# A decoder layer with float32r attention: stacked rows made by 0/1 patterns from one projection of queries and keys, and the last attention unit in paired score banks

## The chip, the cores and the metric

One core of a Trainium2 chip runs the whole layer in one launch. The metric is the device time of that launch in microseconds, lower is better. Engines are named as in the profile: PE (TensorE, and PEld for its weight loads), DVE (VectorE), ACT (ScalarE), POOL (GpSimd), SP (SyncE).

## The reference

`x` has 1024 rows of 128 channels, `ctx` has 6404 rows of 128. All is float32.

```python
def attn(x):                                   # 16 heads of 8 channels
    q, k, v = split_heads(x @ qkv_w + qkv_b)
    a = softmax(einsum('bnhd,bmhd->bhnm', q, k) * 8 ** -0.5)
    return merge(einsum('bhnm,bmhd->bnhd', a, v)) @ proj_w + proj_b
def crossed(x):                                # 6404 gated "hidden" columns, all three weights are ctx
    x1 = x @ ctx.T
    return (gelu_tanh(x1) * x1) @ ctx
x = layernorm(x + attn(x))
x = layernorm(x + crossed(x))
x = layernorm(x + experts(x))                  # router over 8 experts, 2 taken, each 128 -> 256 -> 128 with silu
```

## The kernel before

Work is laid out by hand: each engine has its own instruction list, and the lists meet only through semaphores. PE, ACT, DVE and POOL each run their list in order. Queries are cut into two halves of 512 columns (`halves`), heads into four groups of four (`NG`, `GH`); a unit is one half with one group, so there are 8 units (`UNITS`). A unit has 8 steps (`KB`), one for each block of 128 keys; 64 steps in all (`STEPS`).

**Stacks.** `q_st` and `k_st` hold, for a group and a half, 4 heads x 32 rows (`ROWS`): each head's 8 channels stand there as high and low float32r parts, the rows of one side matched to those of the other so that one product over 32 rows gives the float32 score; the first of the four row blocks carries the row maximum in `q_st` and ones in `k_st`. There are 16 stacks to build. `build(b)` (L757) is one float32 product of `w_rep` (the weights with each head's columns repeated, made by DVE at L1101) with the turned input `x_T`; ACT adds the bias into `full` (L597); `part_stack` on DVE (the first two, L1115 and L1116) or POOL (the rest, L457 and L459) splits off the high part. The bias is brought into the stacked form by four small products (L892) and DVE at L1106.

**Maxima.** For each unit 16 tiles (`UT`) of two heads give the row maxima: PE makes 128x1024 of scores in a pair of banks (L819, or L816 for the first unit, which uses `k_head`, keys of one head with all other rows zero, made by ACT at L636), DVE reduces them (L1126). `split_max` (POOL, L484) and `turn_maxima` (PE, L828 and L831) put them into `q_st`. The first 20 tiles run ahead of the steps, the others two to a step up to step 53. Jobs for DVE (`vec_slot`) alternate between bank pairs 0-1 and 2-3.

**Steps.** PE makes the four score tiles (L850), ACT the exponentials (L652, banks 4 to 6, from step 56 also bank 1), PE the sums with the values (L864, two halves of 256 columns per step, for the step before) into bank 7. Two steps into the next unit its sums are turned (L839) and divided by DVE (L1143, L1147).

**Between.** Score tiles also carry other work, by the tables PROLOGUE (between the first 20 maxima tiles) and IN_STEPS (after the second score tile of a step): builds, the values (L773), and 13 chunks of the transposed context (L786, copied by ACT at L608, split by POOL at L492 and L494). The context is also split in rows by POOL (`split_rows`, L501 and L503) from unit 4 on. From step 56 (`PROJ`) the attended rows of the first half are turned (L722), projected (L880), normalised (DVE L1156, L1167, POOL L466) and at step 62 turned again into `x1`.

**Crossed part.** 102 blocks `k`: three products (L945 to L947), ACT gelu (L682), DVE `hid` (L1302), ACT high part (L666), DVE or POOL (odd k, L560) low part, and four blocks later three products into the sum (L958 to L960). It starts when all context columns and rows are split. The experts follow (L1032 to L1047).

The opening has filler products: `WIDE_WARM_UP` (L745) and `keep_busy` (L755), 256 columns of float32, two passes each.

Of the kernel before, what the change touches and what calls it, by code (L numbers as in the profile page):

```python
# [43 lines left out]
MAX_STEPS = STEPS - UT // 2  # L44

# [10 lines left out]
FIRST_BUILDS = 3  # L56
BUILDS = 4 * NG
FULLS = 4
SPLIT_AT = UT + 2
WIDE_WARM_UP, FIRST_FILL = 4, 4  # L60


PROJ = (56, 9)
# [31 lines left out]
def builds_by_pool(b):  # L95

    return b - 1
# [19 lines left out]
def tiles_before_step(n):  # L117
# [4 lines left out]
    return FIRST_BUILDS + early + later + splits + GH * n  # L122


def turned_maxima_tile(u):

    if u == 0:
        return FIRST_BUILDS + sum(1 for t in range(SPLIT_AT) if between_max_tiles(t))
    return tiles_before_step(KB * u) - GH // 2 - 1


def context_tile(c):

    for t in range(UT + LEAD):
        if between_max_tiles(t) == ("context", c):
            return FIRST_BUILDS + sum(1 for s in range(t) if between_max_tiles(s)) + (t >= SPLIT_AT)
    for n in range(STEPS):
        if between_scores(n) == ("context", c):
            return tiles_before_step(n) + GH // 2


def values_tile(n):

    for t in range(UT + LEAD):
        if between_max_tiles(t) == ("values", n):
            return FIRST_BUILDS + sum(1 for s in range(t) if between_max_tiles(s)) + (t >= SPLIT_AT)


def build_tile(b):

    if b < FIRST_BUILDS:
        return b
    for t in range(UT + LEAD):
        if between_max_tiles(t) == ("build", b):
            return FIRST_BUILDS + sum(1 for s in range(t) if between_max_tiles(s)) + (t >= SPLIT_AT)
    for n in range(STEPS):
        if between_scores(n) == ("build", b):
# [1284 lines left out]
```

## Time and profile before

| | |
|---|---|
| three runs | 449.69, 450.47, 450.75 us, median 450.47 |
| profiled execution | 450.1 us, of which span 448.4 |
| PE / DVE / ACT / POOL busy | 430.1 / 342.9 / 313.6 / 162.7 us |
| opening, to the first scores | 36.0 us |
| 64 steps | 36.0 to 205.4 us |
| crossed part and experts | from 205.4 us |
| mean granted TensorE clock | 0.994 |

The span is from the first instruction to the last. PE is busy nearly everywhere, but products are pipelined and their ends modelled, so that number cannot say how near PE is to its limit. The stages differ in which engine has work waiting, and have to be read one by one.

### The profile page before, as it was taken

To read this page: it belongs to the slowest core of one execution; us is meant where nothing else is said; L and a number is where in the kernel's file an instruction comes from. 1 tells how busy PE (TensorE), PEld (TensorE's weight loads), DVE (VectorE), ACT (ScalarE), POOL (GpSimd) and SP (SyncE) were. 2 spreads that over 40 slices of the span, in tenths; PEclk is the share of its full clock that TensorE was granted. 3 is DMA by queue.
4 is the path that set the end of the run, shared out by engine and by line. 5 is a ranking of instruction groups with operands and counts; after the bars stand their busy time and mean duration, and the time that the engine had idled before them with its cause. 6 is when DMAs were issued, how large, how long until landed. Compare 5 with 4: busy or idle time off the path is not lost.

```text
span 448.4 us, 7776 instructions
## 1 busy us (share of the span) xinstructions
PE 430.1 (96%) x2915; PEld 277.6 (62%) x2915; DVE 342.9 (76%) x559; ACT 313.6 (70%) x571; POOL 162.7 (36%) x181
## 2 busy tenths in 40 slices
PE   8899999999999999999999999999999999999993
PEld 6453444444344343434878888787767868988883
DVE  4998887888999999324888777679798747678654
ACT  3638888888889898889768787877867762342230
POOL 5737035612692645011444444453335421000001
PEclk9999999999999999999999999999999999999997
DMA  7300000000000000003300300000000000000000
GB/s 266 109 1 0 3 2 1 1 1 1 1 1 1 1 1 2 0 1 94 96 2 0 95 0 1 1 1 1 1 1 1 0 0 2 1 1 1 23 1 24
DMA packets 6863, 8.37 MB, mean 19 GB/s; under 512 B 1573, under 2 KB 5161, under 8 KB 6825
## 3 DMA queue, kind: packets, MB, share of 16 engines
q1 hardware_dynamic: 6264, 7.61, 5.5%
q8 instruction: 23, 0.38, 0.4%
q10 hardware_dynamic: 560, 0.26, 0.2%
q14 instruction: 16, 0.12, 0.1%
HBM read 7.35 MB, written 0.52 MB: 18 GB/s over the span
## 4 chain that ended last, share of the span: by engine, by line
PE 79%; DVE 11%; ACT 5%; issue 3%; POOL 1%; POOLq 0%; DVEq 0%; ACTq 0%
PE psum L864 15%; PE psum L850 13%; PE psum L1047 6%; PE psum L945 4%; PE psum L946 4%; PE psum L947 4%; PE psum L958 4%; PE psum L959 4%; PE psum L960 4%; PE psum L1032 3%; PE psum L1034 3%; PE psum L1033 3%; DVE neg_max L1126 3%; DVE hid L1302 2%; PE psum L765 2%
## 5 line engine op out<-in xcount | busy, mean ns | idle before, releaser
L1126 DVE TENSOR_REDUCE neg_max<-psum 128x2 f32<-128x1024 f32 x128 | 149.2, 1218 | 16.4 <-PE psum L819 15.5
L652 ACT ACTIVATE probs<-psum 128x512 f32<-128x512 f32 x256 | 135.1, 597 | 18.1 <-PE psum L850 15.4
L560 POOL TENSOR_TENSOR hid_lo<-hid,hid_hi 128x512 fp32r<-128x512 f32 (+1 forms) x51 | 66.2, 1298 | 102.3 <-ACT hid_hi L666 102.3
L1302 DVE TENSOR_TENSOR hid<-gelu,psum 128x512 f32<-128x512 f32 (+1 forms) x102 | 69.5, 684 | 33.6 <-ACT gelu L682 28.8
L864 PE MATMUL psum<-probs,v_strip 128*32 128x256 f32 x1024 | 81.6, 391 | 2.1 <-ACT o_T L644 1.4
L682 ACT ACTIVATE gelu<-psum 128x512 f32<-128x512 f32 (+1 forms) x102 | 61.1, 599 | 22.0 <-PE psum L947 21.9
L850 PE MATMUL psum<-q_st,k_st 32*128 32x512 f32 x256 | 72.8, 494 | 0.4 <-ACT full L597 0.4
L666 ACT CAST hid_hi<-hid 128x512 fp32r<-128x512 f32 (+1 forms) x102 | 62.8, 615 | 12.0 <-DVE hid L1302 11.2
L850 PEld LDWEIGHTS psum<-q_st,k_st 32*128 32x128 f32 x256 | 32.2, 181 | 51.6 <-ACT probs L652 25.1
L819 PE MATMUL psum<-k_st,q_st 32*128 32x512 f32 x232 | 57.3, 494 | 0.7 <-DVE q_st L1116 0.5
L703 ACT ACTIVATE silu<-psum 128x512 f32<-128x512 f32 x32 | 19.0, 598 | 48.0 <-PE psum L1034 48.0
L958 PE MATMUL psum<-hid_hi,ctx_hi 128*128 128x512 f32 (+1 forms) x102 | 42.2, 413 | 0.7 <-POOL hid_lo L560 0.6
L864 PEld LDWEIGHTS psum<-probs,v_strip 128*32 128x32 f32 x1024 | 20.2, 108 | 35.5 <-issue 17.9
L960 PE MATMUL psum<-hid_lo,ctx_hi 128*128 128x512 f32 (+1 forms) x102 | 40.4, 396 | 0.0
L959 PE MATMUL psum<-hid_hi,ctx_lo 128*128 128x512 f32 x100 | 39.6, 396 | 0.0
L1288 DVE TENSOR_TENSOR hid_lo<-hid,hid_hi 128x512 fp32r<-128x512 f32 (+1 forms) x51 | 35.2, 691 | 0.6 <-ACT hid_hi L666 0.3
L466 POOL TENSOR_SCALAR norm_s<-mean_var 128x4 f32<-128x4 f32 x6 | 1.2, 195 | 85.8 <-DVE mean_var L1159 57.8
L1359 DVE TENSOR_TENSOR act<-silu,psum 128x512 f32<-128x512 f32 x32 | 21.5, 684 | 13.5 <-ACT silu L703 7.4
L1047 PEld LDWEIGHTS psum<-w_T,act 128*128 128x128 f32 x256 | 30.9, 192 | 1.4
L1047 PE MATMUL psum<-w_T,act 128*128 128x128 f32 x256 | 31.0, 275 | 0.0
L1032 PE MATMUL psum<-x_T_hi,w_T_hi 128*128 128x512 f32 x64 | 26.7, 418 | 0.0
L1034 PE MATMUL psum<-x_T_hi,w_T_lo 128*128 128x512 f32 x64 | 25.3, 395 | 0.0
(161 smaller groups left out, 671.1 us busy)
## 6 DMA issues: line engine op xcount, KB each, us to landing
ctx_rows<-in_ctx SPq DMA_DIRECT2D x5, 640.0 KB, 8.8
w_rows<-in_L_ffn_w_weight SPq DMA_DIRECT2D x1, 1024.0 KB, 5.8
x_rows<-in_x SPq DMA_DIRECT2D x2, 256.0 KB, 4.2
out<-x_rows SPq DMA_DIRECT2D x2, 256.0 KB, 2.3
wqkv<-in_L_attn_qkv_w ACTq DMA_DIRECT2D x1, 192.0 KB, 3.3
bias_v<-in_L_attn_qkv_b ACTq DMA_DIRECT2D x1, 64.0 KB, 6.8
wproj<-in_L_attn_proj_w SPq DMA_DIRECT2D x1, 64.0 KB, 10.0
bias_p<-in_L_attn_proj_b SPq DMA_DIRECT2D x1, 64.0 KB, 10.0
```

What stands on the lines that cost most here:

```text
L560: nc.gpsimd.tensor_tensor(hid_lo[0:rows, k % 4, :], hid[0:rows, k % 3, :], hid_hi[0:rows, k % 4, :].bitcast(f32), ALU.subtract).then_inc(x ...
L652: nc.scalar.activation(probs[:, n % 2, hh, :], bank, ACT.Exp, scale=SCALE).then_inc(score_done, 1)
L666: nc.scalar.copy(hid_hi[0:rows, k % 4, :], hid[0:rows, k % 3, :]).then_inc(xa_high, 1)
L682: nc.scalar.activation(gelu[0:rows, k % 2, :], cross_bank(k)[0:rows, :], ACT.Gelu_apprx_tanh).then_inc(xa_gelu, 1)
L850: mm(bank, k_st[rows, g, P * kb:P * (kb + 1)], q_st[rows, g, halves[half]], start=True, stop=True).then_inc(score_ready, 1)
L864: last = mm(pv_bank[VW * hh:VW * hh + VS, cols], v_strip[:, kb, GH * g + hh, :], probs[:, n % 2, hh, cols], start=(kb == 0 and part == 0), ...
L958: mm(acc_banks[th], hi, hid_hi[0:rows, k % 4, :], start=(j == 0), stop=False)
L959: mm(acc_banks[th], lo, hid_hi[0:rows, k % 4, :], start=False, stop=False)
L960: mm(acc_banks[th], hi, hid_lo[0:rows, k % 4, :], start=False, stop=(j == FB)).then_inc(xa_summed, 1)
L1047: last = mm(rows, act[:, 2 * (m % 2) + ib, P * b:P * (b + 1)], w2_T[:, (2 * e + ib) * C:(2 * e + ib + 1) * C], start=(ib == 0), stop=(ib = ...
L1126: V.tensor_reduce(neg_max[:, u, kh, b, 2 * p:2 * (p + 1)], slot.rearrange("p (h k) -> p h k", h=2), axis=AX.X, op=ALU.max, negate=True).th ...
L1302: V.tensor_tensor(hid[0:rows, k % 3, :], gelu[0:rows, k % 2, :], cross_bank(k)[0:rows, :], ALU.mult).then_inc(xa_hid, 1)
```

## The change

- **Projections.** Four float32 products (`project_rows`; keys and queries, each half) take the place of `w_rep`. ACT writes three of them with the bias as float32r high parts (`parts_hi`), DVE takes the low parts from the same bank; the fourth goes through `full` and POOL (`part_last`). Three run first, the fourth after maxima tile 0.
- **Builds.** Each is two float32r products on the group's 32 rows: a 0/1 pattern times the high part, another times the low part, into one bank. ACT copies the bank straight into `q_st` or `k_st` (for keys with a bias that sets the row of ones). No `part_stack` is left.
- **First unit.** `k_head` is made by POOL (`head_keys`) in place of ACT.
- **Order.** PROLOGUE takes contexts 0 to 7 and builds 2 to 6, IN_STEPS context 8 and builds 7 to 15. Contexts 9 to 12 go to steps 55, 57, 59 and 60, as jobs that DVE copies. `PROJ` moves from step 56 to 57, so the last turn of rows is at step 63.
- **Last unit** (steps 56 to 63). Two heads' scores go into a pair of banks (`wide_banks`: 0-1, 4-5, 2-3), one exponential for both; the sums of the step before follow all four scores in one piece. All DVE jobs of these steps use bank 6 alone, each after the one before it has been emptied.
- **Row splits.** They wait for the last build; those of chunks 9 to 12 move into the crossed part, which starts with what it needs first (`cross`, `cross_sum` wait by chunk).
- **Fillers.** Two instead of four ahead of the maxima, two new ones in `turn_maxima(0)` ahead of its wait.

```diff
-WIDE_WARM_UP, FIRST_FILL = 4, 4
-PROJ = (56, 9)
+WIDE_WARM_UP, FIRST_FILL = 4, (0, 2)
+PROJ = (57, 9)
...
-PROLOGUE = {0: ("build", 3), 2: ("build", 4), 4: ("build", 5), 6: ("values", 0), 8: ("context", 0), 9: ("values", 1),
-            11: ("context", 1), 12: ("build", 6), 13: ("context", 2), 15: ("build", 7), 17: ("build", 8), 19: ("build", 9)}
-IN_STEPS = {0: ("build", 10), 1: ("context", 3), 3: ("context", 4), 4: ("context", 5), 5: ("context", 6), 9: ("build", 11),
-            11: ("context", 7), 12: ("context", 8), 13: ("build", 12), 14: ("context", 9), 17: ("context", 10),
-            19: ("build", 13), 20: ("context", 11), 21: ("context", 12), 25: ("build", 14), 29: ("build", 15)}
+PROLOGUE = {0: ("project", 3), 1: ("build", 2), 2: ("values", 0), 4: ("context", 0), 5: ("build", 3), 6: ("context", 1),
+            8: ("context", 2), 9: ("build", 4), 10: ("context", 3), 12: ("context", 4), 13: ("build", 5), 14: ("context", 5),
+            16: ("values", 1), 17: ("context", 6), 18: ("build", 6), 19: ("context", 7)}
+IN_STEPS = {0: ("context", 8), 2: ("build", 7), 4: ("build", 8), 6: ("build", 9), 9: ("build", 10), 12: ("build", 11), 17: ("build", 12),
+            20: ("build", 13), 25: ("build", 14), 28: ("build", 15)}
+TAIL_CONTEXTS = {55: 9, 57: 10, 59: 11, 60: 12}
...
         @block.gpsimd
+            def head_keys(kh):
+                pool.wait_ge(rows_marked, 2)
+                pool.wait_ge(score_done, build_tile(2 * kh) + 1)
+                for hh in (2, 3, 0, 1):
+                    nc.gpsimd.tensor_scalar(k_head[:, hh, halves[kh]], k_st[:, 0, halves[kh]].bitcast(f32), head_rows[:, hh:hh + 1], 1.0,
+                                            ALU.mult, ALU.mult).then_inc(k_head_set, 1)
...
+                if k % 4 == 1 and FIRST_TAIL + k // 4 < CTX_CHUNKS:
+                    split_rows(FIRST_TAIL + k // 4)
...
         @block.scalar
             def take_build(b):
-                nc.scalar.activation(full[:, b % FULLS, :], bank, ACT.Identity, bias=bias_col[:, g, w:w + 1]).then_inc(score_done, 1)
+                if w:
+                    nc.scalar.activation(k_st[:, g, halves[th]], bank, ACT.Identity, bias=top_rows[:, 0:1]).then_inc(score_done, 1)
+                else:
+                    nc.scalar.copy(q_st[:, g, halves[th]], bank).then_inc(score_done, 1)
...
+                if n >= MAX_STEPS:
+                    for w in range(WIDE):
+                        banks = wide_tile()
+                        if w == 0:
+                            sc.wait_ge(pv_done, n - 1)
+                        nc.scalar.activation(probs[:, n % 2, 2 * w:2 * (w + 1), :], banks, ACT.Exp, scale=SCALE).then_inc(score_done, 1)
...
         @block.tensor
             def vec_slot():
+                if tail[0]:
+                    pe.wait_ge(vec_free, n)
+                    pe.wait_ge(score_done, WIDE_FROM)
+                    return tail_bank
...
             def build(b):
-                mm(tile(), w_rep[:, w, GH * g:GH * (g + 1), :, :].rearrange("p h r d -> p (h r d)"), x_T[:, halves[th]],
-                   start=True, stop=True).then_inc(score_ready, 1)
+                bank = tile()
+                rows = slice(ROWS * g, ROWS * (g + 1))
+                mm(bank, patterns[rows, 2 * w, :, :, :].rearrange("p h r d -> p (h r d)"), parts_hi[rows, i, :], start=True, stop=False)
+                mm(bank, patterns[rows, 2 * w + 1, :, :, :].rearrange("p h r d -> p (h r d)"), parts_lo[rows, i, :],
+                   start=False, stop=True).then_inc(score_ready, 1)
...
+                if u == 0:
+                    keep_busy(2)
                 pe.wait_ge(m_made, u + 1)
...
+            def wide_scores(n, w):
+                banks = wide_tile()
+                for i in range(2):
+                    rows = slice(ROWS * (2 * w + i), ROWS * (2 * w + i + 1))
+                    last = mm(banks[:, i, :], k_st[rows, g, P * kb:P * (kb + 1)], q_st[rows, g, halves[half]], start=True, stop=True)
+                last.then_inc(score_ready, 1)
...
+                if n in TAIL_CONTEXTS:
+                    context_transposes(TAIL_CONTEXTS[n])
+                if n >= MAX_STEPS:
+                    for w in range(WIDE):
+                        wide_scores(n, w)
+                    for part in range(2):
+                        weighted_sums(n - 1, part)
...
         @block.vector
+            for i in range(FIRST_PROJECTIONS):
+                w, _ = PROJECTIONS[i]
+                ve.wait_ge(score_done, i + 1)
+                V.scalar_tensor_tensor(out=parts_lo[:, i, :], in0=score_bank(i), scalar=bias_in[:, w:w + 1],
+                                       in1=parts_hi[:, i, :].bitcast(f32), op0=ALU.add, op1=ALU.subtract).then_inc(low_made, 1)
```

## Rows read from the trace of the kernel before

**Rows 1.** Busy us (count) by stretch: PE, PEld, DVE, ACT, POOL; then PEclk, DMA.

```profile
36.04:63.96 27.92, 27.14 (x251) 11.53 (x251) 24.26 (x23) 25.05 (x49) 6.96 (x9) 1.00 0.01 2
63.96:130.97 67.01, 66.18 (x635) 28.36 (x636) 57.85 (x58) 58.79 (x114) 36.24 (x44) 1.00 0.01 1
130.97:150.86 19.89, 19.43 (x202) 8.16 (x203) 18.94 (x20) 17.86 (x36) 11.26 (x15) 1.00 0.00 1
185.56:205.36 19.80, 19.12 (x184) 7.69 (x180) 5.68 (x18) 17.19 (x34) 1.23 (x2) 1.00 0.01 2
```

**Rows 2.** Timeline of plain steps: start us, us, engine, line, count, idle before.

```profile
132.33 8.01 DVE L1126 TENSOR_REDUCE neg_max<-psum 128x2 f32<-128x1024 f32 x7
...
135.02 0.49 PE L850 MATMUL psum<-q_st,k_st 32*128 32x512 f32 x2
...
135.46 0.64 PE L864 MATMUL psum<-probs,v_strip 128*32 128x256 f32 x8
135.55 4.33 ACT L652 ACTIVATE probs<-psum 128x512 f32<-128x512 f32 x8
136.03 0.35 PEld L850 LDWEIGHTS psum<-q_st,k_st 32*128 32x128 f32 x2 [0.41 <-issue]
...
137.25 0.50 PE L850 MATMUL psum<-q_st,k_st 32*128 32x512 f32 x2
```

**Rows 3.** Timeline of a step with a build, then one with a context.

```profile
73.22 1.12 PE L765 MATMUL psum<-x_T,w_rep 128*128 128x512 f32 x2
...
74.28 0.64 PE L864 MATMUL psum<-probs,v_strip 128*32 128x256 f32 x8
...
76.61 0.63 PE L786 MATMUL psum<-ident,ctx_rows 128*128 128x128 f32 x4
```

**Rows 4.** Groups by line: shapes, count, busy us, mean ns, idle before.

```profile
L597 ACT ACTIVATE full<-psum,bias_col 128x512 f32<-128x512 f32 x16 | 11.0, 689 | 12.3 <-PE psum L765 12.1
L457 POOL TENSOR_SCALAR high_p<-full,low_rows_of 128x512 fp32r<-128x512 f32 x14 | 9.7, 695 | 34.8 <-ACT full L597 34.4
...
L608 ACT COPY ctx_T<-psum 128x512 f32<-128x512 f32 x12 | 7.2, 597 | 1.2 <-PE psum L786 1.0
...
L608 ACT COPY ctx_T<-psum 128x260 f32<-128x260 f32 x1 | 0.4, 383 | 0.0
```

**Rows 5.** Timeline of the crossed part: two 512-column products in a row.

```profile
208.05 0.39 PE L945 MATMUL psum<-x1a_T_hi,ctx_T_hi 128*128 128x512 f32 x1
...
208.28 0.39 PE L946 MATMUL psum<-x1a_T_lo,ctx_T_hi 128*128 128x512 f32 x1
```

**Rows 6.** Timeline of the opening, to the first maxima product.

```profile
6.68 0.69 DVE L1103 COPY x_T<-psum 128x512 f32<-128x512 f32 x1 [0.51 <-PE psum L749]
...
7.72 2.82 PE L765 MATMUL psum<-x_T,w_rep 128*128 128x512 f32 x6
...
8.93 1.48 ACT L597 ACTIVATE full<-psum,bias_col 128x512 f32<-128x512 f32 x2 [1.24 <-PE psum L765]
...
12.75 0.50 PE L819 MATMUL psum<-k_st,q_st 32*128 32x512 f32 x2 [0.48 <-DVE q_st L1116]
```

**Rows 7.** Timeline of the turned maxima of unit 0.

```profile
33.97 0.52 PEld L831 LDWEIGHTS psum<-ident_r,m_pad 128*128 128x128 f32 x4 [0.72 <-POOL m_pad L485]
```

**Rows 8.** Timeline of the last unit: the projection and the last sums.

```profile
188.15 1.16 PE L880 MATMUL psum<-wproj,att_T 128*128 128x128 f32 x8
...
206.25 1.07 PE L864 MATMUL psum<-probs,v_strip 128*32 128x256 f32 x16
```

**Rows 9.** Timeline of POOL in the crossed part.

```profile
224.36 1.30 POOL L560 TENSOR_TENSOR hid_lo<-hid,hid_hi 128x512 fp32r<-128x512 f32 x1 [1.48 <-ACT hid_hi L666]
```

**Rows 10.** Groups by line of filler products; the stretch behind the last product.

```profile
L745 PE MATMUL psum<-ident_rep,ident 128*128 128x256 f32 x8 | 3.6, 633 | 0.0
...
L755 PE MATMUL psum<-x_T,ident 128*128 128x256 f32 x8 | 1.9, 379 | 0.0
...
444.00:448.40 4.40, 0.00 (x0) 0.00 (x0) 1.11 (x4) 0.00 (x0) 0.47 (x1) 0.50 0.21 60
```

More of the change, by code:

```diff
@@ L44 @@
 MAX_STEPS = STEPS - UT // 2
+WIDE = GH // 2
 FB = F // P
@@ L121, in tiles_before_step, with tile_of, project_tile, last_build_for @@
     splits = 1 + sum(1 for m in range(n) if m % KB == KB - 1 and m // KB + 1 < UNITS)
-    return FIRST_BUILDS + early + later + splits + GH * n
+    return FIRST_TILES + early + later + splits + GH * min(n, MAX_STEPS) + WIDE * max(n - MAX_STEPS, 0)
 def turned_maxima_tile(u):
     if u == 0:
-        return FIRST_BUILDS + sum(1 for t in range(SPLIT_AT) if between_max_tiles(t))
+        return FIRST_TILES + sum(1 for t in range(SPLIT_AT) if between_max_tiles(t))
     return tiles_before_step(KB * u) - GH // 2 - 1
-def context_tile(c):
+def tile_of(what):
     for t in range(UT + LEAD):
-        if between_max_tiles(t) == ("context", c):
-            return FIRST_BUILDS + sum(1 for s in range(t) if between_max_tiles(s)) + (t >= SPLIT_AT)
+        if between_max_tiles(t) == what:
+            return FIRST_TILES + sum(1 for s in range(t) if between_max_tiles(s)) + (t >= SPLIT_AT)
     for n in range(STEPS):
-        if between_scores(n) == ("context", c):
+        if between_scores(n) == what:
             return tiles_before_step(n) + GH // 2
[L142 to L146, printed above, removed]
+def project_tile(i):
+    return i if i < FIRST_PROJECTIONS else tile_of(("project", i))
 def build_tile(b):
[L151 to L157, printed above, removed]
-            return tiles_before_step(n) + GH // 2
-FOUR_FROM = tiles_before_step(MAX_STEPS)
+    return FIRST_PROJECTIONS + b if b < FIRST_BUILDS else tile_of(("build", b))
+def last_build_for(t):
+    u, i = divmod(t, UT)
+    if u >= NG:
+        return 2 * NG + u
+    return 3 * u + (2 if i >= UT // 2 else 1)
+def tail_job(c):
+    n = [m for m, chunk in TAIL_CONTEXTS.items() if chunk == c][0]
+    attended = sum(1 for u in range(1, UNITS) if KB * u + 2 <= n)
+    first_half = sum(1 for m in (PROJ[0], PROJ[0] + 1, PROJ[0] + 6) if m <= n)
+    return MAX_TILES + attended + first_half + c - FIRST_TAIL
+WIDE_FROM = tiles_before_step(MAX_STEPS)
 SCORE_TILES = tiles_before_step(STEPS)
@@ L615, in take_between @@
             def take_between(what):
+                if what and what[0] == "project":
+                    take_projection(what[1])
                 if what and what[0] == "build":
@@ L709, in _ @@
             mm = nc.tensor.matmul
-            jobs = [0]
+            jobs, tail = [0], [False]
             def vec_slot():
@@ L782, in context_transposes @@
                     pe.wait_ge(ctx_rest_here, 16)
-                bank = tile()
+                bank = tile() if c < FIRST_TAIL else vec_slot()
                 for n, j in enumerate(blocks):
@@ L788, in context_transposes @@
                         last = nc.tensor.transpose(bank[:, P * n:P * n + FR], ctx_rest[:, :], ident[0:FR, 0:FR])
-                last.then_inc(score_ready, 1)
+                last.then_inc(score_ready if c < FIRST_TAIL else vec_ready, 1)
             def between(what):
+                if what and what[0] == "project":
+                    project_rows(what[1])
                 if what and what[0] == "build":
@@ L906, in _ @@
                 u, kb = divmod(n, KB)
+                if n == MAX_STEPS:
+                    last_max_job = jobs[0]
+                    tail[0] = True
                 if kb == 2 and u:
@@ L1073, in _ @@
             V = nc.vector
-            links, jobs, norms = [0], [0], [0]
+            links, jobs, norms, tail = [0], [0], [0], [False]
             def link(ins):
```

273 lines of the change are left out of this document (136 added, 137 removed).

## Prediction

> **What bounds the kernel now.** The page names PE as the busiest engine, but busy time does not say that it is the bound everywhere, so the view to read first is the busy time by stretch. The stretches of [rows 1] are cut at the transposes of a finished unit (L839) or at a step's start. The eight plain steps from 130.97 take 19.89 us with PE busy 19.43, DVE 18.94 and ACT 17.86: three engines within 10% of each other, PE first. The 24 steps before (10 to 33) hold stack builds and context transposes between the scores, and take 67.01. The surplus is 67.01 - 3 x 19.89 = 7.3 us, for six context chunks and four builds, 0.7 each: what stands between the scores is paid in full.
>
> The timeline of a plain step [rows 2] shows why. From score pair to score pair of the next step is 2.23 us on PE (135.02 to 137.25). ACT's eight exponentials take 4.33 us, 0.541 each, so 2.16 per step. DVE's maxima, seven in 8.01 us, take 1.145 each back to back, so 2.29 for a step's two. No engine has much over: an inserted item costs whichever is longer, its PE time or its ACT time less the 0.09 that ACT has to spare.
>
> **Builds and contexts in the steps.** A context chunk holds PE for 0.63 us and ACT for 0.60 [rows 3, 4]; I take 0.64. A build of before is a float32 product of two passes, 73.22 to 74.28, 1.06 us on PE, then 0.69 on ACT [rows 3, 4]. With six contexts at 0.64 = 3.8, the 7.3 leave 3.5 for four builds, 0.87 each, in steps 10 to 33.
>
> A build of after is two float32r products on 32 rows each. The trace has no such pair. The four row-group products of a step hold PE for 0.44 together (135.02 to 135.46, [rows 2]). Successive 512-column products that follow each other start 0.23 us apart (208.05 to 208.28 [rows 5]), so two hold PE for 0.46. Nearest is that figure. ACT then needs 0.69 for a key stack and 0.60 for a query stack, less 0.09: 0.60 or 0.51. ACT is now the longer; I take 0.50 us per build. Bounds: 0.25 if one of the two overlaps with the score pairs, as row groups do with each other, and ACT's pass falls into the time that it waits for scores anyway, 0.87 if it costs what the old ones do. The old part pass, 0.70 us and a second pass on POOL (L457, [rows 4]), was nobody's path in the steps and its removal earns nothing there.
>
> - Steps 10 to 33: surplus before 7.3; after five builds, 2.5. Saved 4.8.
> - Steps 0 to 9: before 27.92 us. Before them stood four contexts and two builds (4 x 0.64 + 2 x 0.87 = 4.3); now one context and four builds (2.6). Saved 1.7, and step 0 has no sums yet, so its context partly hides: 1.8. VectorE does not stop it: 20 maxima at 1.145 are 22.9 of what would be 26.1.
> - Steps 34 to 54: nothing changes on the path, 0.
> - Step 55 receives context 9: +0.6.
>
> **The opening.** Before, the first maxima product starts at 12.75 [rows 6]. The chain after: the first half of x_T is copied at 7.37 (6.68 + 0.69); the first projection takes as long as the first build did (7.72 to ACT's start at 8.93, 1.21), so ACT starts at 8.66, 0.69 each, and the next ones as far apart as PE's two-pass products let them, 0.8 to 0.9: 8.66, 9.45, 10.31, ending 11.0. VectorE forms low parts behind them, 0.69 each, at 9.4 and 10.2. Build 0 is ready about 0.75 after its low part but waits for ACT until 11.05, build 1 is taken from 11.8 to 12.4. Maxima start at 12.45 to 12.5, 0.26 earlier. What is queued behind these waits on PE is only the two filler products (0.95 us), which fit. From there VectorE is the bound (maxima every 1.145 us), and the eight contexts (0.60), two values (0.9), five builds (0.5) and one projection (1.06) fall between maxima products of 0.25 to 0.47 us: at most 1.1 per tile, under 1.145. POOL now makes k_head, eight passes of 0.70 like L457 [rows 4]: the first two from 11.8 to 13.2, needed at maxima tile 4 near 17.6; the last at 18.4, needed at tile 8 near 22. Hidden by 3.6 us. At the turned maxima of unit 0 the PE load of L831 starts at 33.97 after waiting for POOL [rows 7]; the two fillers now ahead of that wait cost 0.95 us from about 32.7, so they end with it: 0.15 lost. Net 0.2 gained; bounds -0.7 (0.5 lost) to +0.7.
>
> **The last unit.** The exponentials of a pair become one of 128x1024. From the copies, 597 ns at 512 columns and 383 at 260 [rows 4], a column is 0.85 ns, so 597 + 435 = 1.03 us, less the 0.056 by which neighbours overlap: 0.98, against 2 x 0.541 = 1.08. The Trainium skill (ScalarE: Activation LUTs, What ACT_TABLE_LOAD costs) has 186 ns + 0.833 N with immediate operands and 93 ns of overlap, an estimate of 0.95; the trace's 0.597 for 512 columns against its 0.612 agrees. By that the sixteen would be 0.5 us shorter in all than by the rows.
>
> Sixteen sums in one piece take 1.07 us (L864 x16 [rows 8]) against 2 x 0.64 in halves [rows 2], the last 0.07 of each beside what follows; four score products take 0.44. So a step holds PE for 1.45 instead of 2.0. The Trainium skill (TensorEngine Tiling (Array Packing), Key Properties) states that a change of tiling mode drains TensorE; the 0.41 us of "issue" idle ahead of a weight load in [rows 2] fits, and it would put the gain on having two changes per step in place of four, which is the same 0.5.
>
> So a plain late step is set by ACT, 1.96. But every other product of the tail now shares one bank and waits until VectorE has emptied it. The stretch took 19.80 us before [rows 1]. Counted now from the end of step 55's last exponential: step 57 has the attended transposes (0.6), a copy by DVE of 0.69 (as the one in [rows 6]) with 0.1 either side, then context 10 (0.6), so its scores start at 3.1 where ACT was free at 2.5 with the copy of o_T. Step 58 has 0.6, a division, about as long as the copy, and the projection of 1.16 [rows 8], of which 1.09 holds what follows: scores at 7.05, ACT free at 5.6. Then 59 and 60 with contexts 11 and 12 end at ACT 11.5 and 13.4, 61 at 15.3, 62 at 17.2, 63 at 19.4 after a wait of 0.3 for the transposed rows. Saved 0.4. Bounds: ACT alone would need 16 x 0.98 + 0.6 = 16.3, saving 3.5; and if every one of the seven single-bank jobs is served one after the other with PE's steps, 7 x 1.5 + 8 x 1.45 = 22.1, a loss of 2.3. The hand sequence lies between; I take it.
>
> **The crossed part.** POOL gets four row splits of 1.9 us (0.6 for the high part, 1.3 for the low) at k = 1, 5, 9, 13. Between its low parts it has 1.5 to 1.9 idle (one row of the 51 in [rows 9]), so the next low part is up to 1.2 late, and it is used about 1.3 us after it ends. I charge 0.2 (0 to 0.8).
>
> **Sum.** -0.2 - 1.8 - 4.8 + 0.6 - 0.4 + 0.2 = -6.4. The profiled execution took 450.1 (span 448.4 and 1.7 around it), so 443.7 after; the median of the runs, 450.47, stands 0.37 above that execution, so 444.0.
>
> **Rivals.**
> - The builds stay as dear as before (0.87, the drain and ACT's pass in series, with three more of them in the steps). For: the old build's 0.69 on ACT was already there and is not shorter. Against: 0.6 us of PE go. The steps would then save 9 x 0.64 - 3 x 0.87 = 3.2 instead of 6.6: 447.4. Chance 0.15.
> - The tail runs at ACT's pace, the single-bank waits falling into slack: 3.5 saved there instead of 0.4: 440.9. For: PE has 0.5 us per step over. Against: PE takes its queue in order, so a wait for VectorE holds the scores. Chance 0.12.
> - The single bank serialises the whole tail (2.3 lost, not 0.4 saved): 446.7. Chance 0.08.
> - The clock falls in the opening, the one that ends slower. The builds there get shorter and the fillers before the first maxima go from four to two, so PE stands idle more between 7 and 33 us. The granted clock of before was 1.00 in every stretch until the products ended [rows 1], and 0.50 after [rows 10]; the eight 256-column passes at the very start took 3.6 us, as many a little later 1.9, the two levels of 1.2 and 2.4 GHz. At the low one a maxima pair with a context takes 1.9 x 1.1 = 2.1 us against VectorE's 1.145, so twelve such tiles cost 11.4: 455. It decides from seven tiles on. Against: DVE's pace already left PE half idle in that stretch before, at full clock. Chance 0.06.
> - My forecast, 0.59.
>
> **Range.** The forecast's own spread is +-1.7 (nine builds at +-0.12, opening +-0.5, tail +-1.2). 441.2 to 447.4 reaches to the dear builds and the serialised tail and leaves out the tail at ACT's pace (0.12) and the clock (0.06). Changes within 0.2% (0.9 us) cannot be told from none. Faster 0.91 (the first three rivals and the forecast, less 0.03 for a dear build and a serialised tail together, which is the no-change case), same 0.03, slower 0.06.
>
> **What would show it.** Right: units from step 10 to 34 take about 20.9, 20.9 and 20.4 us; in a build step the ACT pass, not PE's two products, ends last; the first maxima product starts before 12.8 and none of tiles 4 to 15 waits for POOL; the tail's exponentials last 0.98 apart with gaps of about 1 and 1.5 us at steps 57 and 58, all eight steps in 19.4; low parts in the crossed part keep PE waiting under 0.3. Wrong: gaps on PE ahead of the turned maxima, a granted clock under 1.00 before 200 us, or a tail near 16.5 or 22.

## The result and the profile after

The changed kernel takes 449.57 us (median of 18 runs, 447.09 to 450.14) against 450.25 for the kernel before on the same chip (18 runs, 449.49 to 451.02). The ratio is 0.998, 95% interval [0.9971, 0.999]: 0.7 us gained where 6.4 were forecast. The profiled execution took 449.8 us with a span of 448.1 (before: 450.1 and 448.4).

Where the two traces part is read best from the start of one and the same piece of work in both. All times are starts in the timelines, in us.

| piece of work | before | after | change over the piece above |
|---|---|---|---|
| first maxima product | 12.75 | 13.18 | +0.43 |
| first score product | 36.05 | 36.77 | +0.29 |
| transposes of unit 0 (step 10) | 63.89 | 63.34 | -1.27 |
| transposes of unit 3 (step 34) | 130.90 | 126.07 | -4.28 |
| transposes of unit 5 (step 50) | 170.68 | 166.06 | +0.21 |
| first crossed product | 205.36 | 200.81 | +0.07 |
| last sum product of block 13 | 231.78 | 228.14 | +0.91 |
| last sum product of block 16 | 237.54 | 237.49 | +3.59 |
| last sum product of block 101 | 364.99 | 364.67 | -0.27 |

So the changed kernel stood 4.55 us ahead when the crossed part began, and had nothing left of it three blocks after block 13. The stretches of after, cut at the same work as [rows 1] (busy us and count of PE, PEld, DVE, ACT, POOL, then the granted clock of PE and DMA); the fourth runs from the end of step 55's last exponential to the end of step 63's, and the last two lie around blocks 14 to 16:

```profile
36.77:63.34 26.57, 26.42 (x242) 11.31 (x242) 23.93 (x23) 24.60 (x49) 12.38 (x14) 1.00 0.01 2
63.34:126.07 62.73, 62.11 (x617) 26.43 (x614) 57.23 (x58) 55.70 (x107) 8.73 (x14) 1.00 0.01 1
126.07:146.08 20.01, 19.55 (x205) 8.21 (x202) 18.94 (x20) 17.86 (x35) 7.67 (x10) 1.00 0.00 1
182.01:201.71 19.70, 17.08 (x194) 8.50 (x190) 9.58 (x21) 15.79 (x18) 5.99 (x8) 1.00 0.01 2
230.00:234.00 4.00, 2.25 (x10) 1.90 (x11) 3.90 (x8) 1.62 (x3) 0.82 (x2) 0.84 0.00 0
234.00:240.00 6.00, 6.00 (x25) 4.90 (x24) 4.73 (x9) 3.81 (x7) 2.51 (x2) 0.82 0.01 1
```

The 24 steps from 10 on take 62.73 where [rows 1] has 67.01, and the eight plain ones 20.01 against 19.89. The last two rows are the only ones between 14 and 440 us with a granted clock under 1.00.

The opening of after, for [rows 6]: the transposes of x, the copy of its first half, the first two high parts, the first maxima product.

```profile
6.01 1.75 PE L786 MATMUL psum<-ident,x_rows 128*128 128x128 f32 x8
...
7.11 0.69 DVE L1174 COPY x_T<-psum 128x512 f32<-128x512 f32 x1 [3.90 <-PE psum L786]
...
9.16 1.46 ACT L609 ACTIVATE parts_hi<-psum,bias_in 128x512 fp32r<-128x512 f32 x2 [0.79 <-PE psum L804]
...
13.18 0.50 PE L871 MATMUL psum<-k_st,q_st 32*128 32x512 f32 x2
```

A build in the steps, after ([rows 3] has a build of before): two products on 32 rows each, then ScalarE's pass.

```profile
69.27 0.47 PE L818 MATMUL psum<-parts_hi,patterns 32*128 32x512 f32 x1
...
70.02 0.69 ACT L618 ACTIVATE k_st<-psum,top_rows 128x512 fp32r<-128x512 f32 x1
...
70.46 0.50 PE L904 MATMUL psum<-q_st,k_st 32*128 32x512 f32 x2
...
70.99 1.60 ACT L677 ACTIVATE probs<-psum 128x512 f32<-128x512 f32 x3 [0.28 <-PE psum L904]
```

The fillers and the products at the turned maxima of unit 0, after, for [rows 7]:

```profile
33.95 1.02 PE L792 MATMUL psum<-x_T,ident 128*128 128x256 f32 x4
34.63 0.74 PE L885 MATMUL psum<-ident_r,m_pad 128*128 128x128 f32 x4
```

The last unit on ScalarE, after: paired exponentials, with the idle time ahead of them.

```profile
182.20 1.94 ACT L672 ACTIVATE probs<-psum 128x1024 f32<-128x1024 f32 x2 [0.19 <-PE psum L915]
184.02 0.59 ACT L663 COPY o_T<-psum 128x512 f32<-128x512 f32 x1
185.81 1.94 ACT L672 ACTIVATE probs<-psum 128x1024 f32<-128x1024 f32 x2 [1.19 <-PE psum L915]
189.84 9.58 ACT L672 ACTIVATE probs<-psum 128x1024 f32<-128x1024 f32 x10 [2.09 <-PE psum L915]
199.77 1.94 ACT L672 ACTIVATE probs<-psum 128x1024 f32<-128x1024 f32 x2 [0.35 <-PE psum L915]
```

And what POOL does ahead of the second half's root at blocks 13 to 15, after ([rows 9] is what it did between low parts before):

```profile
224.45 1.29 POOL L566 TENSOR_TENSOR hid_lo<-hid,hid_hi 128x512 fp32r<-128x512 f32 x1 [1.65 <-ACT hid_hi L691]
225.69 0.40 POOL L516 CAST ctx_hi<-ctx_rows 128x256 fp32r<-128x256 f32 x1
226.17 0.74 POOL L518 TENSOR_TENSOR ctx_lo<-ctx_rows,ctx_hi 128x256 fp32r<-128x256 f32 x1
226.97 0.63 POOL L522 CAST ctx_hi<-ctx_rest 4x128 fp32r<-4x128 f32 x1
227.68 0.45 POOL L523 TENSOR_TENSOR rest_lo<-ctx_rest,ctx_hi 4x128 fp32r<-4x128 f32 x1
228.22 0.20 POOL L478 TENSOR_SCALAR norm_s<-mean_var 128x4 f32<-128x4 f32 x1
228.50 1.02 POOL L479 TENSOR_TENSOR norm_s<-norm_s,minus_half 128x4 f32<-128x4 f32 x1
```

L566 are the low parts of hid. L516 to L523 are the row split of chunk 12, in four pieces, 2.4 us from 225.69 to 228.13: the two pieces on 4 partitions (L522, L523) cost 1.08 of it. L478 and L479 are the root, and it starts only behind them. VectorE's x_rows and TensorE's transposes of them follow in the same stretch of after:

```profile
228.82 0.40 PE L1021 MATMUL psum<-x1a_T_hi,ctx_T_lo 128*128 128x512 f32 x1
...
229.56 2.04 DVE L1232 TENSOR_SCALAR x_rows<-pre_norm,mean_var,norm_s 128x128 f32<-128x128 f32 x4 [1.51 <-POOL norm_s L479]
...
231.75 0.63 PE L751 MATMUL psum<-ident,x_rows 128*128 128x128 f32 x4 [2.53 <-DVE x_rows L1232]
...
233.50 0.63 PE L1020 MATMUL psum<-x1a_T_lo,ctx_T_hi 128*128 128x512 f32 x1
```

The same three pieces before the change:

```profile
229.72 1.01 POOL L467 TENSOR_TENSOR norm_s<-norm_s,minus_half 128x4 f32<-128x4 f32 x1
...
231.15 2.08 DVE L1167 TENSOR_SCALAR x_rows<-pre_norm,mean_var,norm_s 128x128 f32<-128x128 f32 x4
...
233.38 0.63 PE L722 MATMUL psum<-ident,x_rows 128*128 128x128 f32 x4 [0.50 <-DVE x_rows L1167]
```

After the change VectorE idles 1.51 for the root and TensorE 2.53 for x_rows, against none and 0.50 before. The product at 233.50 then takes 0.63 where its like at 228.82 took 0.40: that is the stretch of granted clock 0.84 and 0.82 above, the lower of the two levels (1.2 GHz) for a part of it.

### The profile page after: what moved, and what is told of

It reads as the page before. It is cut to its first block, busy times and chain, and to the rows that moved or that the text cites. A ratio compares the mean times of both kernels' runs of the same rounds, so it can differ in the third digit from the quotient of the medians.

```text
span 448.1 us, 7759 instructions
## 1 busy us (share of the span) xinstructions
PE 426.5 (95%) x2915; PEld 279.4 (62%) x2915; DVE 345.5 (77%) x561; ACT 307.6 (69%) x547; POOL 144.0 (32%) x163
## 4 chain that ended last, share of the span: by engine, by line
PE 77%; DVE 11%; POOL 4%; ACT 4%; issue 3%; POOLq 0%; DVEq 0%; ACTq 0%
PE psum L930 15%; PE psum L904 12%; PE psum L1120 6%; PE psum L1019 4%; DVE neg_max L1185 4%; PE psum L1032 4%; PE psum L1020 3%; PE psum L1105 3%; PE psum L1021 3%; PE psum L1033 3%; PE psum L1034 3%; PE psum L1107 3%; PE psum L1106 3%; POOL hid_lo L566 2%; DVE hid L1373 2%
## 5 line engine op out<-in xcount | busy, mean ns | idle before, releaser
L1185 DVE TENSOR_REDUCE neg_max<-psum 128x2 f32<-128x1024 f32 x128 | 148.2, 1219 | 13.2 <-PE psum L871 13.2
L677 ACT ACTIVATE probs<-psum 128x512 f32<-128x512 f32 x224 | 118.6, 598 | 15.4 <-PE psum L904 13.0
L566 POOL TENSOR_TENSOR hid_lo<-hid,hid_hi 128x512 fp32r<-128x512 f32 (+1 forms) x51 | 66.5, 1305 | 87.4 <-ACT hid_hi L691 87.4
L930 PE MATMUL psum<-probs,v_strip 128*32 128x256 f32 x1024 | 79.9, 390 | 2.2 <-ACT o_T L663 1.4
L904 PE MATMUL psum<-q_st,k_st 32*128 32x512 f32 x224 | 65.5, 495 | 0.0
L904 PEld LDWEIGHTS psum<-q_st,k_st 32*128 32x128 f32 x224 | 29.8, 181 | 44.4 <-ACT probs L677 23.8
L930 PEld LDWEIGHTS psum<-probs,v_strip 128*32 128x32 f32 x1024 | 21.1, 108 | 34.9 <-issue 15.5
L1359 DVE TENSOR_TENSOR hid_lo<-hid,hid_hi 128x512 fp32r<-128x512 f32 (+1 forms) x51 | 36.7, 720 | 0.6 <-ACT hid_hi L691 0.3
L496 POOL CAST m_pad<-neg_max 128x16 fp32r<-128x16 f32 x8 | 1.7, 212 | 97.5 <-DVE neg_max L1195 97.5
L1430 DVE TENSOR_TENSOR act<-silu,psum 128x512 f32<-128x512 f32 x32 | 21.5, 683 | 13.2 <-ACT silu L728 7.4
L478 POOL TENSOR_SCALAR norm_s<-mean_var 128x4 f32<-128x4 f32 x6 | 1.2, 197 | 86.5 <-DVE mean_var L1224 58.5
## 6 DMA issues: line engine op xcount, KB each, us to landing
bias_p<-in_L_attn_proj_b SPq DMA_DIRECT2D x1, 64.0 KB, 10.2
```

What stands on the lines that cost most here:

```text
L566: nc.gpsimd.tensor_tensor(hid_lo[0:rows, k % 4, :], hid[0:rows, k % 3, :], hid_hi[0:rows, k % 4, :].bitcast(f32), ALU.subtract).then_inc(x ...
L677: nc.scalar.activation(probs[:, n % 2, hh, :], bank, ACT.Exp, scale=SCALE).then_inc(score_done, 1)
L904: mm(bank, k_st[rows, g, P * kb:P * (kb + 1)], q_st[rows, g, halves[half]], start=True, stop=True).then_inc(score_ready, 1)
L930: last = mm(pv_bank[VW * hh:VW * hh + VS, cols], v_strip[:, kb, GH * g + hh, :], probs[:, n % 2, hh, cols], start=(kb == 0 and part == 0), ...
L1185: V.tensor_reduce(neg_max[:, u, kh, b, 2 * p:2 * (p + 1)], slot.rearrange("p (h k) -> p h k", h=2), axis=AX.X, op=ALU.max, negate=True).th ...
```

## The experiments

My theory after the result: the lead is lost on POOL, whose queue now holds the four late row splits; the last of them stands ahead of the second half's root. Rivals: the fall of TensorE's clock is the cause by itself; the lead would have been given back at the next wait anyhow, wherever POOL stood. Kernels with the same last column shared a chip and its runs of the kernel before.

| kernel | median us (runs) | ratio to before, 95% interval | before there |
|---|---|---|---|
| changed kernel | 449.57 (18) | 0.998 [0.9971, 0.999] | 450.25 |
| chunk 12's split later | 445.92 (6) | 0.9924 [0.99, 0.9948] | 449.61 |
| filler products in the wait | 448.18 (5) | 0.9964 [0.9952, 0.9976] | 449.61 |
| no filler at the turned maxima | 448.75 (10) | 0.9972 [0.996, 0.9984] | 449.61 |
| all four splits later | 445.36 (4) | 0.9892 [0.9876, 0.9909] | 450.15 |
| two narrow exponentials | 450.28 (12) | 0.9985 [0.9966, 1.0004] | 450.15 |
| tail sums in halves | 452.79 (6) | 1.007 [1.0046, 1.0093] | 450.15 |
| scores ahead of the second job | 448.74 (10) | 0.9964 [0.9952, 0.9977] | 450.15 |
| before, with POOL work added | 453.90 (6) | 1.0077 [1.0056, 1.0099] | 450.23 |
| three edits together | 444.19 (4) | 0.9861 [0.9847, 0.9875] | 450.23 |
| and contexts 11, 12 behind the scores | 443.81 (4) | 0.986 [0.9846, 0.9874] | 450.23 |

The profile of each gives the same three stretches from the timeline: from the first crossed product to block 13's last sum, from there to block 16's, and from there to block 101's.

| kernel | to block 13 | 13 to 16 | 16 to 101 |
|---|---|---|---|
| before | 26.42 | 5.76 | 127.45 |
| changed kernel | 27.33 | 9.35 | 127.18 |
| chunk 12's split later | 27.31 | 5.80 | 127.38 |
| filler products in the wait | 27.32 | 7.71 | 127.25 |
| no filler at the turned maxima | 27.33 | 7.74 | 127.25 |
| all four splits later | 26.49 | 5.78 | 127.28 |
| before, with POOL work added | 26.48 | 8.13 | 127.39 |

**One split moved.** The changed kernel, with the row split of chunk 12 behind the root.

```
-                if k % 4 == 1 and FIRST_TAIL + k // 4 < CTX_CHUNKS:
-                    split_rows(FIRST_TAIL + k // 4)
+                if k in (1, 5, 9, 21):
+                    split_rows(FIRST_TAIL + (1, 5, 9, 21).index(k))
```

> Theory A (a normalisation waits behind a row split on POOL): the last row split, 2.4 us with its four pieces, stands in POOL's list ahead of the root of the second half at block 13; moved to block 21 it lets the root start 2.4 us earlier, PE's wait for the normalised rows falls from 2.5 to about 0.5 us, and the clock doesn't fall. The lead over the kernel before stays at 3.6 us through the crossed part: 446.3. Rival B (the clock falls there by itself, the wait is only where it is seen): the wait of PE shrinks by 2 us at most and the clock still goes to 0.5 for 3.4 us: 447.6 to 449. Rival C (the split costs by being on POOL at all, through the memory port that POOL and VectorE share): no change, 449.6.

Its timeline, where the root, x_rows and the transposes stand:

```profile
224.63 0.19 POOL L478 TENSOR_SCALAR norm_s<-mean_var 128x4 f32<-128x4 f32 x1
...
224.91 1.01 POOL L479 TENSOR_TENSOR norm_s<-norm_s,minus_half 128x4 f32<-128x4 f32 x1
...
226.33 2.09 DVE L1232 TENSOR_SCALAR x_rows<-pre_norm,mean_var,norm_s 128x128 f32<-128x128 f32 x4
...
228.57 0.63 PE L751 MATMUL psum<-ident,x_rows 128*128 128x128 f32 x4 [0.56 <-DVE x_rows L1232]
```

The root comes 3.59 us earlier than in the changed kernel: 2.4 of it is the split that no longer stands ahead of it, as expected, and 1.2 is an earlier opening in this execution (first maxima product at 11.95 against 13.18, first crossed product at 199.62 against 200.81). VectorE starts x_rows without idling, and TensorE waits 0.56, as before the change (0.50). The stretch from block 13 to 16 is back at 5.80, and by the medians the kernel gains 3.7 us on before, the changed one 0.7. The whole loss of that stretch hung on the place of one split. One of its six runs took 448.85 at a mean clock of 0.983, the others 445.09 to 446.29.

Moving the late splits the other way, to where POOL waits for the last unit's maxima, gives no kernel with a right result and has no time: the low rows of ctx are written over the memory of the rows that the context transposes of steps 55 to 60 still read, so these splits can't start before those transposes.

**All four moved.** The splits go to k = 17, 21, 25 and 29.

```
+                if k in (17, 21, 25, 29):
+                    split_rows(FIRST_TAIL + (17, 21, 25, 29).index(k))
```

> All four late row splits on POOL are moved behind the second half's root (to k = 17, 21, 25, 29 of the crossed part); the run before it moved only the last one (445.92 us). My theory: the lead of 4.5 us at the first crossed block falls to 3.6 by k = 3 to 13 because POOL's low parts wait behind the splits of chunks 9 to 11, and comes back whole: 445.0 to 445.3. Rival: those 0.9 us are lost to TensorE itself or to VectorE, and the time stays at 445.9.

POOL in the first blocks, in the changed kernel:

```profile
207.69 1.07 POOL L516 CAST ctx_hi<-ctx_rows 128x512 fp32r<-128x512 f32 x1
208.84 1.29 POOL L518 TENSOR_TENSOR ctx_lo<-ctx_rows,ctx_hi 128x512 fp32r<-128x512 f32 x1
210.09 2.98 POOL L566 TENSOR_TENSOR hid_lo<-hid,hid_hi 128x512 fp32r<-128x512 f32 x2
```

and in this one:

```profile
206.40 1.30 POOL L566 TENSOR_TENSOR hid_lo<-hid,hid_hi 128x512 fp32r<-128x512 f32 x1 [8.60 <-ACT hid_hi L691]
208.41 1.29 POOL L566 TENSOR_TENSOR hid_lo<-hid,hid_hi 128x512 fp32r<-128x512 f32 x1 [0.72 <-ACT hid_hi L691]
```

In the changed kernel the second low part could start only at 210.09, behind chunk 9's split; here at 208.41, and no wait is left on TensorE (in the changed kernel it was 0.58 ahead of a sum). The stretch to block 13 falls from 27.33 to 26.49, near the 0.9 expected. In the times the step from one split moved to four is 0.6 us, with overlapping ranges.

**The same work in the kernel before.** Nothing of the change; four operations on 256 columns each are added on POOL behind block 13's low part. They write memory that is not read then.

```
+                if k == 13:
+                    for _ in range(2):
+                        link(tensor_copy(acc_T[:, 1, 0:256], ident twice))
+                        link(tensor_tensor(acc_T[:, 1, 256:512], ident twice, acc_T[:, 1, 0:256], ALU.subtract))
```

> The kernel before, and nothing of the change: only four operations on 256 columns are added on POOL ahead of the second half's root, at k = 13 (a copy and a difference, twice, into memory that nothing reads then; about 0.4 + 0.75 us each pair, 2.3 in all). If POOL's work ahead of the root is what took the 3.5 us, this kernel is slower than before by 2.0 to 3.5: 452.2 to 453.7, with TensorE waiting over 2 us for x_rows ahead of the second half's transposes, and a fall of the granted clock behind that wait in the profile or in most runs. Rival: the loss needs the changed kernel's other order (its shorter lead); then 450.2 to 450.7.

```profile
228.03 1.30 POOL L560 TENSOR_TENSOR hid_lo<-hid,hid_hi 128x512 fp32r<-128x512 f32 x1 [2.39 <-ACT hid_hi L671]
...
229.28 0.40 POOL L568 COPY acc_T<-ident 128x256 f32<-128x256 f32 x1
...
232.21 0.19 POOL L466 TENSOR_SCALAR norm_s<-mean_var 128x4 f32<-128x4 f32 x1
...
233.54 2.04 DVE L1172 TENSOR_SCALAR x_rows<-pre_norm,mean_var,norm_s 128x128 f32<-128x128 f32 x4 [1.90 <-POOL norm_s L467]
...
235.73 0.63 PE L727 MATMUL psum<-ident,x_rows 128*128 128x128 f32 x4 [2.87 <-DVE x_rows L1172]
```

The added work holds POOL from 229.28 to 232.12. The root, at 229.44 before, starts at 232.21; VectorE idles 1.90 for it, TensorE 2.87 for x_rows. The stretch from block 13 to 16 grows by 2.37, in a kernel that has no lead to lose. The median is 453.90, 3.7 above before and 0.2 above what I expected at most; the profiled run took 452.41. So the loss needs neither the stacked rows nor the new tail. The rival that the lead was doomed is refuted by both kernels that move splits, which keep it to the end.

**Filler products in the wait.** Eight products of 512 columns on TensorE ahead of the wait for the second half's x_rows, on a bank that is overwritten.

```
                 slot = vec_slot()
+                if norms == 2:
+                    for _ in range(8):
+                        mm(slot[:, 0:512], ctx_T_hi[:, 0:P], x1_T_hi[0][:, :], start=True, stop=True)
                 pe.wait_ge(normed, norms)
```

> Eight float32r products of 512 columns, 0.23 us each, fill PE's wait for the normalised rows at block 18 and write a bank that nothing reads before it is overwritten. They take no wait away. If the clock falls because PE stands idle 2.5 us there, it now stays at 1.00 and the 1.4 us that six products at the lower level cost come back: 448.1; the wait itself, 2.0 us, stays. If the clock falls for another reason, no change or 0.1 worse: 449.6.

The profile shows no lowered clock behind the wait and 7.71 from block 13 to 16, so 1.64 less than the changed kernel, with the x_rows as late as there. But in this same execution the clock fell elsewhere, in the first steps:

```profile
39.00:43.00 4.00, 4.00 (x32) 1.53 (x29) 3.22 (x4) 2.46 (x5) 3.84 (x5) 0.57 0.00 0
```

TensorE was busy all through the 8 us before, so no long wait stood ahead of this fall. Steps 0 to 9 took 27.56 us there against 26.57 in the changed kernel's profile, 1.0 more; a first maxima product at 12.22 in place of 13.18 hid it in the total. The edit touches nothing of that stretch. The mean clock of a run, 0.991 here as in most runs of the changed kernel, therefore cannot say where the clock fell. As to the wait, the next experiment's profile shows 7.74 with no filler, after a wait of 2.48:

```profile
231.10 0.63 PE L751 MATMUL psum<-ident,x_rows 128*128 128x128 f32 x4 [2.48 <-DVE x_rows L1230]
```

A low clock behind the wait is therefore not in every execution: of seven profiled kernels that leave the split ahead of the root or add work there, four (the changed kernel, narrow exponentials, halves, scores first) took 9.30 to 9.36 from block 13 to 16, and three (this one, the next and the one with POOL work added) 7.71 to 8.13. What the 2.5 us wait costs at full clock is 2.0; the rest, 1.6, is the clock. In the kernel with added POOL work the three runs at a mean clock of 0.992 to 0.995 took 451.84 to 453.46 and the three at 0.989 to 0.991 took 454.34 to 455.36. Whether the eight products prevent the fall is not shown: 448.18 (447.80 to 448.60) meets the 448.1 expected, but lies within the range of the changed kernel's runs and rests in part on where the clock fell in five runs, of which one is profiled.

**No filler at the turned maxima.** Two products of 256 columns less in unit 0.

```
-                if u == 0:
-                    keep_busy(2)
```

> The two fillers ahead of the wait for the first unit's maxima are gone. In the trace they end 0.55 us after POOL has released PE: if that is their price, 449.0, and the first scores come 0.5 us earlier. If they hold the clock up there, it falls in the opening and the time rises by more than 2 us: over 451.5.

```profile
34.12 0.66 PE L883 MATMUL psum<-ident_r,m_pad 128*128 128x128 f32 x4
```

In the changed kernel the turned row sums were ready to be loaded and the queue still held fillers until 34.63; here they start at 34.12. First score product 36.19 against 36.77, from the same first maxima product at 13.18, and the 0.6 us stays to the first crossed product (200.20 against 200.81). No lowered clock follows in the opening.

**Two narrow exponentials.** Paired banks, each emptied by two passes of 512 columns.

```
-                        activation(probs[:, n % 2, 2 * w:2 * (w + 1), :], banks, Exp)
+                        activation(probs[:, n % 2, 2 * w, :], banks[:, 0, :], Exp)
+                        activation(probs[:, n % 2, 2 * w + 1, :], banks[:, 1, :], Exp)
```

> The paired banks stay, but ScalarE empties each pair with two 128x512 exponentials in place of one of 128x1024. If ScalarE sets the pace of the last unit as in my working (0.98 per pair against 2 x 0.541), sixteen pairs cost 0.1 each where ScalarE is the bound, eight to ten of them: 450.3 to 450.6, and the unit 0.8 to 1.2 us longer. Rival: the single bank and VectorE set the pace of the unit; then it changes nothing, 449.6.

From the transposes of unit 5 to the first crossed product 35.11 us against 34.75: 0.36, where ScalarE at 0.1 per pair in ten of sixteen pairs would have made 1.0. In time the two can't be told apart (450.28 against 449.57, intervals overlapping). ScalarE binds in less of the tail than I took.

**Sums in halves.** Paired banks and wide exponentials, but a half of the sums behind each pair of score products.

```
                     for w in range(WIDE):
                         wide_scores(n, w)
-                    for part in range(2):
-                        weighted_sums(n - 1, part)
+                        weighted_sums(n - 1, w)
```

> Wide banks and wide exponentials stay, but in the last unit each half of the sums stands behind its pair of scores, as before the change (four changes between score and sum products per step in place of two). If what a step gains on TensorE (1.45 in place of 2.0) matters, the unit is 1 to 3 us longer: 450.6 to 452.6. Rival: ScalarE's 1.95 per step covers TensorE's 2.0 nearly, and the one-bank waits end earlier since scores stand less far behind: within 0.5 us of 449.6.

The same stretch takes 38.20, 3.45 more than the changed kernel's, and the kernel is slower than before. Groups by line between 166 and 206 us, weight loads of the sums (L930) and of the paired scores (L915), busy and mean, then idle time before them; first the changed kernel, then this one:

```profile
L930 PEld LDWEIGHTS psum<-probs,v_strip 128*32 128x32 f32 x240 | 5.6, 108 | 8.1 <-ACT probs L672 2.8 <-issue 2.2 <-ACT probs L677 1.5
...
L915 PEld LDWEIGHTS psum<-q_st,k_st 32*128 32x128 f32 x32 | 1.8, 183 | 2.1 <-ACT probs L672 0.8 <-ACT probs L677 0.7 <-issue 0.5
```

```profile
L930 PEld LDWEIGHTS psum<-probs,v_strip 128*32 128x32 f32 x240 | 4.8, 108 | 7.8 <-issue 4.6 <-ACT probs L672 1.5 <-ACT probs L677 1.5
...
L915 PEld LDWEIGHTS psum<-q_st,k_st 32*128 32x128 f32 x32 | 3.0, 183 | 5.4 <-issue 3.9 <-ACT probs L672 0.7 <-ACT probs L677 0.7
```

"Issue" time ahead of these loads grows from 2.2 + 0.5 to 4.6 + 3.9, by 5.8 us, for 16 more changes between the 32-row products and the 32-column ones: 0.36 a change as an estimate, next to the 0.41 in [rows 2]. Waits for ScalarE shrink at the same time, so all idle time ahead of these loads grows only from 10.2 to 13.2, and the stretch by 3.45, or 0.22 a change. By the Trainium skill (TensorEngine Tiling (Array Packing), Key Properties), changing the tiling mode drains TensorE; the trace agrees in that idle time stands ahead of the loads at a change.

**Scores ahead of the second job.** In steps 57 and 58 TensorE's queue has context 10's transposes and the projection behind the step's score products.

```
                     for w in range(WIDE):
                         wide_scores(n, w)
+                    if n == PROJ[0]:
+                        context_transposes(TAIL_CONTEXTS[n])
+                    if n == PROJ[0] + 1:
+                        project(0)
                     for part in range(2):
                         weighted_sums(n - 1, part)
```

> In steps 57 and 58 TensorE issues context 10's transposes and the first projection behind the step's score products, so that its wait for VectorE to empty the single bank no longer holds the scores. If this queue order makes ScalarE's gaps of 1.19 and 2.09 us there, they shrink to under 0.5 each and 1.5 to 2.5 us are saved: 447.1 to 448.1, unless the lead is lost again at the second half's root, where the last row split stands unmoved: then the root waits for the split in full and 448.6 to 449.6 remain. The start of the first crossed block tells the two apart: it should lie near 199 in place of 200.8 either way. Rival: VectorE's late copies feed the gaps (division and projection in series), and the start stays at 200.5 to 201.

Unit 5's transposes to the first crossed product: 33.93 against 34.75, 0.82 saved, half of what I expected. ScalarE's idle time ahead of its wide exponentials went from 3.9 only to 3.3 us: the gap of step 57 is gone, but 0.92 and 1.80 remain at steps 58 and 59, where the queue order of TensorE puts the projection (1.13) and context 11 (0.6) in front of the next scores. The start of block 14's stretch was as slow as in the changed kernel (9.36).

**Together.** The splits behind the root, no filler at the turned maxima, scores first in steps 57 and 58:

> Three edits of the changed kernel together: all four row splits behind the second half's root (445.36 alone), no filler ahead of the turned maxima (0.6 us earlier there), and in steps 57 and 58 the scores ahead of context 10's transposes and of the projection (0.8 us in the unit). If the three are independent, their gains add: 445.4 - 0.6 - 0.8 = 444.0, range 443.3 to 444.5. Rival: the shorter lead is given back at a later wait, as the change's own was: 445.0 to 445.4.

444.19 (442.87 to 444.35): the gains add, to 0.2 of it. And with contexts 11 and 12 too behind the scores:

> As the run before it, and contexts 11 and 12 (steps 59 and 60) too are issued behind the step's scores. In the profile of the run with only two of them moved, ScalarE's longest gap was 1.80 us at step 59, where TensorE had 0.6 us of context 11 ahead of the scores behind the sums: 0.5 to 0.6 us each for two steps where the scores come late, so 443.0 to 443.6. Rival: the later contexts' transposes then hold the sums, whose probabilities come free later, and nothing is gained: 444.0.

ScalarE in that tail:

```profile
185.99 1.94 ACT L672 ACTIVATE probs<-psum 128x1024 f32<-128x1024 f32 x2 [0.93 <-PE psum L913]
189.01 7.74 ACT L672 ACTIVATE probs<-psum 128x1024 f32<-128x1024 f32 x8 [1.08 <-PE psum L913]
197.09 1.94 ACT L672 ACTIVATE probs<-psum 128x1024 f32<-128x1024 f32 x2 [0.34 <-PE psum L913]
```

The gaps are 0.93, 1.08 and 0.34, and the unit's stretch is 33.48, another 0.35. The median, 443.81, is 0.4 below the former with overlapping ranges, so that step is seen in the trace and not in the times. It is 1.4% faster than the kernel before on its chip, by 6.4 us, where the changed kernel gained 0.7.

## Why the prediction missed

The forecast was 444.0, the range 441.2 to 447.4, and the time is 449.57. Its steps, in its own order:

- **Steps 10 to 33, -4.8.** Measured -4.28. Units of 21.09, 21.04 and 20.60 us against the 20.9, 20.9 and 20.4 named. Less three times the 20.01 of eight plain steps, the surplus is 2.7 for five builds, 0.54 each where I took 0.50. The size was right, the sign to look for was not: after its build pass ScalarE idled 0.28 for the scores at 70.46 (the rows of the build above), so TensorE's two products, 0.6 from 69.27 to the sums, ended last, not ScalarE's pass.
- **Steps 0 to 9, -1.8.** Measured -1.27. The rest of 0.5 was not pursued.
- **Steps 34 to 49, 0.** Measured +0.21 over two units.
- **Opening, -0.2.** Measured +0.72 to the first score product, just outside my bounds of 0.7 either way. Two parts. To the first maxima product it was +0.43: the eight transposes of x took 1.75 us at 6.01, the same eight 1.07 in the timeline of before, and what follows them is later by as much. This part belongs to the execution: in the profiles of the ten kernels with the changed opening (this one and nine of the experiments') the first maxima product starts between 11.95 and 13.18. From there it was +0.29, and the two fillers ahead of the turned maxima cost 0.58 (the kernel without them), not the 0.15 I took. I had them start at 32.7; they started at 33.95.
- **POOL's k_head.** Right: the k_head products waited for VectorE and ScalarE, never for POOL.
- **Last unit and step 55, +0.6 - 0.4.** Measured +0.07 from unit 5's transposes on. The exponentials come 0.97 apart, the eight steps take 19.70 against the 19.4 named, the gaps are at steps 57 and 58 with 1.19 and 2.09 against 1 and 1.5. The halves confirm what the paired order gives: without it, 3.45 more.
- **The crossed part, +0.2 (0 to 0.8).** This is the step that failed. Measured +0.91 to block 13 and +3.59 behind it. I charged each split to the low part behind it, and the splits at k = 1, 5 and 9 alone took more than my upper bound: two pieces of 0.60 and 1.3 are long beside idle times of 1.5 to 1.9, but in the first blocks POOL had only 0.7 to 0.9 between low parts, as the run with all splits moved shows. Above all, I did not name what else is queued on POOL behind the split at k = 13: the root of the second half's norm, which VectorE and then TensorE wait for. It had no slack even before: x_rows follow it within 0.5 us, and TensorE waited 0.50. So of the split's 2.4 us (I had taken 1.9) about 2.0 went through at full clock.
- **The clock.** My rival that ends slower had it fall in the opening. In the profiled execution it did not; it fell behind the new wait, and cost 1.6 us. It can fall early too: in the profile with filler products in the wait it did so at 39 to 43 us and cost 1.0, far from the 11.4 of the rival. What makes it fall stays open.

Put together: the lead at the first crossed product was 4.55 in place of the 6.6 that my terms make (0.9 missed in the opening, 0.5 each in steps 0 to 9 and 10 to 33, 0.2 in the plain steps), and the crossed part took 4.5 of it in place of 0.2. The rivals were about the size of the gains; none was about who waits for POOL in the crossed part, so the range missed too.

## What to carry over

A step moved onto a queue delays everything behind it on that queue, not only the next piece of its own kind: list each instruction behind it with its consumer and that consumer's slack. A lead of some microseconds is real only once it has passed each later wait whose releaser keeps its old time; look there first when a large gain in one stage leaves the total unmoved. And where a wait on TensorE grows to 2.5 us, look for the lower clock behind it in more than one execution: here it was there in four profiles of seven. A mean clock alone does not say where it fell.

## What the runs showed of the hardware

- The same wait of about 2.5 us on TensorE was followed by the lower clock level in some executions (products of 512 columns 0.63 in place of 0.39 us) and in others not. The changed kernel's mean granted clock was 0.991 to 0.992 in 17 of 18 runs, and the one at 0.995 was the fastest, 447.09. The lower level also came once at 39 us after 8 us of busy TensorE, so such a wait is not its only occasion.
- A change between 32-row score products and 32-column sums costs TensorE 0.2 to 0.4 us, an estimate from 16 more of them: 0.22 by the length of the stretch, 0.36 by the idle time without a releaser ahead of the weight loads.
- The x_rows operation on 128x128 took VectorE 0.34 at its median; the four of the first half took 3.28 us together in the changed kernel at 193.81, while POOL split columns, and those of the second 2.04 at 229.56 while POOL made a low part. The Trainium skill (Advanced Engine Details and Errata, Mode Summary) has the second SBUF port of VectorE shared with GpSimd, so that they block each other when VectorE reads with both ports; the trace agrees in that only those beside a busy POOL were long.
- Two operations on 4 partitions of 128 columns took POOL 0.63 and 0.45 us, where the same two operations on 128 partitions of 256 columns took 0.40 and 0.74: fewer partitions made them hardly cheaper.
